# A graph network kernel: row tables cleared by ScalarE, a normalisation that runs further ahead of its message layer, and an output release that waits one store sooner

### What is the reference?

```python
h = jnp.maximum(_layernorm(x, axis=-1), 0.0)
x = x + _L0_gnn_ref(h, edge_index, W1, b1, W2, b2)       # hypergraph block, two convolutions
h = jnp.maximum(_layernorm(x, axis=-1), 0.0)
x = x + _L1_gnn_ref(edge_index, h, ...)                  # three layers of the following
# h = x @ W
# agg = segment_sum(h[src] * dinv[src] * dinv[dst], dst) + dinv * dinv * h
# x = batch_norm(relu(agg + b)) * gamma + beta
```

### Which lines change?

Five parts. The memset of `slots.g` on GpSimd at the start is gone; ScalarE writes the same zeros as a Copy of a broadcast column, after its loop in the second n stage. The norm's lead over the sums goes from 5 pairs to 7, and its small tables from 4 buffers to 8. The scaling of a group (`apply`) comes one turn later than the root it reads (p - 2 for p - 1). The first job sizes are 2, 2, 4 for 4, 4. In `finish_rows` the completion of store c - 3 (before: c - 4) is awaited ahead of load c.

```diff
@@ hyperedges_to_nodes, scalar
                 if stage == 1:
+                    rows = net.nothing[:, 0:1].broadcast_to([P, CT * AW])
+                    nc.scalar.activation(tables.slots.g[:, :, :].rearrange("p t f -> p (t f)"), rows, ACT.Copy)
                     tables.roots(act)
@@ SlotTables.constants
-        nc.gpsimd.memset(slots.g[:, :, :], 0.0)
@@ Norm
-NORM_LAG = 5
-NORM_SIZES = [4, 4] + [8] * 23
+NORM_LAG = 7
+NORM_RING = 8
+NORM_SIZES = [2, 2, 4] + [8] * 23
...
-        self.total, self.spread = ([sb(f"{n}{k}", [P, 8]) for k in range(4)] for n in ("total", "spread"))
+        self.total, self.spread = ([sb(f"{n}{k}", [P, 8]) for k in range(NORM_RING)] for n in ("total", "spread"))
...
         if late:
-            for n in self.starting(p - 1):
+            for n in self.starting(p - 2):
                 apply(n)
@@ finish_rows, sync
-                for c in range(NC + 4):
+                for c in range(NC + 3):
                     if 2 <= c < NC + 2:
                         store(c - 2)
-                    if 4 <= c:
-                        pass_chunk(c - 4)
+                    if 3 <= c:
+                        pass_chunk(c - 3)
                     if c < NC:
                         load(c)
```

More of the change, by code:

```diff
@@ L1695, in centre @@
             _, edges, at, _ = self.jobs[n]
-            total = self.total[n % 4][:, 0:size]
+            total = self.total[n % NORM_RING][:, 0:size]
             if edges:
@@ L1709, in variance @@
             dve.wait_ge(m.sq_ready.sem, m.sq_ready.at(n + 1))
-            nc.vector.tensor_reduce(self.spread[n % 4][:, 0:size], self.square[n % 3][:, 0:size, :], AX.X, ALU.add).then_inc(m.root_in.sem, 1)
+            nc.vector.tensor_reduce(self.spread[n % NORM_RING][:, 0:size], self.square[n % 3][:, 0:size, :], AX.X, ALU.add).then_inc(m.root_in.sem, 1)
         def apply(n):
             rows, part, size = self.part(n)
-            edges, spread = self.jobs[n][1], self.spread[n % 4][:, 0:size]
+            edges, spread = self.jobs[n][1], self.spread[n % NORM_RING][:, 0:size]
             dve.wait_ge(m.root_out.sem, m.root_out.at(n + 1))
@@ L1739, in scalar @@
             size = self.jobs[n][3]
-            spread = self.spread[n % 4][:, 0:size]
+            spread = self.spread[n % NORM_RING][:, 0:size]
             act.wait_ge(m.root_in.sem, m.root_in.at(n + 1))
```

### What did one profiled run look like?

One profiled execution on the slowest core, in us unless ns is written; L12 is line 12 of the kernel. 1 busy time (PEld: TensorE's weight loads), 2 busy tenths in 40 slices (PEclk: granted clock), 3 DMA queues, 4 the chain that ended last, 5 costly groups with the idle time before them and its releaser, 6 DMA issues. The chain is left out here.

```text
span 2118.1 us, 27602 instructions
## 1 busy us (share of the span) xinstructions
PE 1434.7 (68%) x7560; PEld 1000.0 (47%) x7560; DVE 1226.7 (58%) x2797; ACT 915.8 (43%) x2323; POOL 1141.0 (54%) x1100
## 2 busy tenths in 40 slices
PE   1887201027888882788888899999799999333331
PEld 0444101023444441676767677777577777222220
DVE  5877633327999993676677344444455554554441
ACT  1999000003888884344444244444334443222220
POOL 4000033533788786777730477771077775277675
PEclk9999655555888886899899899999899999555555
DMA  6993112116888874433320377777456665799993
GB/s 160 331 408 145 23 19 22 19 19 188 268 262 267 271 249 149 104 49 47 47 36 21 98 191 186 185 189 182 142 176 218 209 206 167 271 330 336 328 322 119
DMA packets 191785, 368.37 MB, mean 174 GB/s; under 512 B 101854, under 2 KB 116069, under 8 KB 188071
## 3 DMA queue, kind: packets, MB, share of 16 engines
q1 hardware_dynamic: 134708, 333.40, 48.1%
q0 software_dynamic: 36768, 23.08, 7.3%
q10 hardware_dynamic: 20179, 10.35, 1.8%
HBM read 191.61 MB, written 212.40 MB: 191 GB/s over the span
## 5 line engine op out<-in xcount | busy, mean ns | idle before, releaser
L1805 POOL DMA_INDIRECT slot_s<-slot_rows,slot_from_i x392 | 396.2, 1011 | 304.1 <-POOLq L1792 185.2
L1304 POOL DMA_INDIRECT slot_g<-node_floats,slot_node_i x198 | 250.7, 1266 | 97.4 <-issue 64.0
L1956 PE MATMUL p_sums<-p_hot,slot_s 128*66 128x256 f32 x784 | 248.5, 400 | 65.9 <-DVE p_hot L1848 63.8
L2181 POOL DMA_INDIRECT out<-slot_g,slot_node_i x198 | 197.7, 998 | 125.1 <-SPq L2098 66.3
L1957 PE MATMUL p_sums<-ident,slot_g 128*66 128x128 f32 x1176 | 232.7, 281 | 0.0
L1801 POOL DMA_INDIRECT slot_s<-node_floats,slot_src_i x196 | 191.9, 979 | 68.7 <-issue 59.4
L1860 DVE TENSOR_TENSOR slot_g<-p_r,slot_share 128x128 f32<-128x128 f32 x297 | 86.6, 292 | 230.3 <-ACT p_r L1913 230.2
L2135 PE MATMUL fr_ps<-ident,slot_s 128*128 128x128 f32 x392 | 96.2, 428 | 173.4 <-ACT slot_s L2123 173.4
L1905 ACT ACTIVATE p_turn<-p_sums 66x512 f32<-66x512 f32 x196 | 116.4, 594 | 203.4 <-PE p_sums L1957 203.4
L1957 PEld LDWEIGHTS p_sums<-ident,slot_g 128*66 128x66 f32 x1176 | 162.7, 143 | 67.5 <-issue 10.9
L1967 PEld LDWEIGHTS p_prod<-slot_slot_w,p_turn 66*128 66x128 f32 x1188 | 171.5, 200 | 48.4 <-issue 45.9
(11 more groups left out here) (436 smaller groups left out, 3136.6 us busy)
## 6 DMA issues: line engine op xcount, KB each, us to landing
p_z<-z_units SPq DMA_DIRECT2D x98, 512.0 KB, 4.6
z_units<-p_z SPq DMA_DIRECT2D x98, 512.0 KB, 3.1
node_floats<-zero SPq DMA_DIRECT2D x21, 1232.0 KB, 31.9
node_floats<-slot_s SPq DMA_DIRECT2D x49, 528.0 KB, 4.9
slot_s<-node_floats SPq DMA_DIRECT2D x49, 528.0 KB, 6.8
slot_s<-x_rows SPq DMA_DIRECT2D x49, 512.0 KB
z_units<-ds_z SPq DMA_DIRECT2D x49, 512.0 KB
slot_s<-z_units SPq DMA_DIRECT2D x49, 512.0 KB, 5.3
```

The costliest lines, as they stand in the source:

```text
L1304: pool.indirect_dma_start(out=slots.g[:, n, :], out_offset=None, in_=net.rows[:, :], in_offset=bass.IndirectOffsetOnAxis(ap=slots.node_i[: ...
L1805: pool.indirect_dma_start(out=slots.s[:, t, 0:GW], out_offset=None, in_=table[:, :], in_offset=bass.IndirectOffsetOnAxis(ap=slots.from_i[: ...
L1956: nc.tensor.matmul(view[:, j, :, :], slots.s[:, 2 * p + j, :], hot[p % HOTS][:, j, :, :], start=True, stop=False)
L2181: pool.indirect_dma_start(out=out[:, :], out_offset=bass.IndirectOffsetOnAxis(ap=slots.node_i[:, n:n + 1], axis=0), in_=slots.g[:, n, 0:F] ...
```

### How long did it take before?

| what | value |
|---|---|
| time, median of 3 runs | 2134.66 us (2127.3 to 2135.53) |
| the profiled execution | 2119.84 us, span 2118.1 us |
| ScalarE busy, 100 to 140 us (`count_nodes`) | 39.13 us of 40 |
| DMA share, 140:180 and 180:220 us | 0.93 and 0.00 |
| ScalarE in the second n stage | index copy at 429.18 us, then 27.09 us idle, root at 456.48 us |
| first message layer, first and last pair summed by TensorE | 852.36 and 1172.83 us |
| TensorE there: busy and granted clock, 860 to 1000 us | 117.46 us of 140, 0.91 |
| a pair at the end of that layer, where no norm job is left (gram to gram, L1976) | 1167.06 to 1169.48 us |
| gathers of that layer (L1801), 196 | first 835.1, last 1085.5 us |
| last whole chunk's store issued in `finish_rows` | 2077.96 us |

### What happened to the run time?

Change in run time: -3.3%.

The changed kernel takes 2060.44 us (2056.24 to 2064.57) against 2130.98 us (2125.94 to 2135.53) in the same comparison: ratio 0.9669, 95% interval 0.9634 to 0.9705. The profiled execution took 2056.24 us, with a span of 2054.3 us for 2118.1 us before: 63.8 us less. The table places these 63.8 us; the medians are 70.5 us apart, and the rest is not placed.

What follows compares the result with a forecast made beforehand. The prediction saw three stages with a limit each: counting's late start, VectorE's pace in the first message layer, GpSimd's release in the last stage. Its terms, -12 - 53 + 6 - 5 = -64, gave 2073 us, range 2052 to 2102.

Steps and rivals of the forecast that it cites:

- the pace: First message layer: scaling one turn later takes 97 pairs from 3.3 to 2.75 us a pair, 53 us less.
- a later first pair: First message layer: the first pair must wait for the gathers of eight pairs, about 6 us more.
- three near limits: First message layer, per pair: VectorE's own work about 2.55 us, gathers every 2.55 us, TensorE 2.42 us without norm left.
- The allowance: First message layer: three limits so close do not overlap ideally and norm work is lumpier, so 2.75 us a pair.
- counting starts 11.8 us sooner: Counting: without GpSimd's 10.98 us memset the VectorE instruction of 12.07 us shortens (its like takes 0.26), about 11.8 us less.
- The transfers of counting: Counting: its transfers are over before 180 us and hide nothing.
- Writing the zeros on ScalarE: Before the root: the new clearing, at most some 15 us, fits into ScalarE's 27.09 us of idle time.
- four scatters, 5 us: Last stage: GpSimd is released one chunk earlier, four scatters of 1.28 us, 5 us less at the end.
- The strongest way to the other side: Last stage: stores land late under load, every load is held 1.5 us (+73), ending near 2146 us; no chance given.
- 5.3 us there: Last stage: chunks come every 5.3 us and the awaited store lands in 3.9 us, so the wait costs little.

### Why was the prediction right?

**What made the kernel faster.** The main cause is that VectorE no longer stands behind a square root. In the first message layer VectorE was the limit: it had 77.6 us of waits for ScalarE's root, which ScalarE took in program order behind its other work of the same turn. Scaling a group one turn later removed these waits, and the layer, from its first gather to the sums of the fixed rows, fell from 342.4 to 292.4 us. With only the scaling moved back, and all else of the change kept, the wait was 76.4 us again, that stretch was 346.5 us, and the kernel took 2112.78 us for 2060.44 us. Of the 63.8 us between the two profiled spans, 50.0 us are this; 11.0 us are the memset, 6.7 us the release in the last stage, and 3.9 us were given back in between.

**The message layer.** The forecast took the pace from 3.3 to 2.75 us a pair, 53 us less, and charged 6 us for a later first pair, net 47. Measured are 57.6 us less from the first to the last pair's sums (319.8 to 262.2 us), 7.5 us more before the first, and 50.0 us less in all. The pace fell from 3.30 to 2.70 us.

**What limits it now.** The forecast had three near limits, VectorE's own work and the gathers at 2.55 us a pair each and TensorE at 2.42 us, and allowed 0.2 us because such limits do not overlap ideally. That step was wrong for the gathers: they come every 2.70 us (263.7 us for 195 steps of a tile), 5% slower than before (250.4 us). In the changed kernel they set the pace: VectorE waits 42.8 us for gathered rows, and the layer ends 28.7 us behind the last gather, for 92.0 us before. So the pace was met with a reason that the forecast did not have, which is luck in part. The allowance itself is not refuted: with a lead of five pairs VectorE had no wait for gathered rows from 965 to 1086 us, TensorE waited for VectorE once in four pairs, and the pace was 2.69 us all the same. How fast the layer would go with quicker gathers was not tried.

**The lead of seven pairs.** It bought nothing. With a lead of five and the later scaling the kernel took 2056.91 us. There TensorE waited 23.3 us for groups that were scaled in the very turn that sums them, and the first pair came 6.6 us sooner after the first gather; the two cancel, 292.3 us of layer for 292.4 us. The prediction charged the lead with its cost at the start and did not ask what it would give.

**The memset.** The forecast was that without GpSimd's 10.98 us memset one VectorE instruction falls from 12.07 to 0.26 us and counting starts 11.8 us sooner; measured are 11.0 us. The term was 0.8 us too large because the instruction lasts 1.15 us in the changed kernel; in the three further kernels without the memset it lasted 0.31 or 0.32 us, and ScalarE started 11.5 us sooner than before. With the clearing back on GpSimd it lasted 12.07 us again and the kernel took 2072.54 us. It began 0.42 us ahead of the memset before the change and ended 0.67 us behind it. The Trainium skill, on "SBUF — State Buffer", section "Who interferes with whom", says that GpSimd and VectorE have a pair of ports in common which one instruction holds for its whole length, and that a tensor_scalar of VectorE may enter the mode that needs it; the trace agrees in that the two do not run side by side, 12.07 us beside the long memset and 1.15 us without it. That VectorE's instruction, which started first, ended last fits with its having been held itself, though no run shows that: when it started at 29.67 us in the kernel before, GpSimd was in a row of short instructions that ran on into the memset without a gap.

```profile
29.50 0.34 POOL L1055 IOTA st_pos<- 98x256 f32 x1
29.80 0.34 POOL L1057 IOTA st_base<- 98x256 f32 x1
30.09 10.98 POOL L1059 MEMSET slot_g<- 128x13068 f32 x1
```

The transfers of counting, over before 180 us, hid none of the gain.

**The clearing on ScalarE.** Writing the zeros on ScalarE was put at some 15 us at most, in 27.09 us of idle time; it took 11.09 us and left 16.00 us.

**The last stage.** Letting GpSimd scatter one chunk sooner was put at four scatters, 5 us; 6.7 us were measured behind the last whole store, and with the release put back alone the 6.7 us were lost again. The strongest way to the other side, stores that land late and hold every load, did not come: the store landed in 4.3 us at the median, SyncE waited for one only once, 2.7 us, and the loads came every 5.6 us, as before the change. The forecast had read 5.3 us there, which changes nothing in its step.

**The sum.** The terms came to 64 us, and the two profiled spans differ by 63.8 us. So close a match is luck: the pace gave 4.6 us more than its term and the last stage 1.7 us more, while counting gave 1 us less, the first pair cost 1.5 us more, and 3.9 us in the stages between were not in the sum. Taken off the 2134.66 us known then, 64 us give 2071 us and not the 2073 us of the forecast; the median came out at 2060.44 us, within the range of 2052 to 2102 us.

### What carries over to other kernels?

When an engine at its limit waits for a small result of an engine with idle time, look at the order of work in the turn: reading the result one turn later was worth 54 us of 346 us here (346.5 to 292.4 us). Then ask what comes next, and expect the gain to end at the next limit, here the gathers, with the handing over between VectorE and TensorE close behind; a lead of seven pairs gave nothing over one of five. When a short instruction of VectorE lasts as long as its neighbour on GpSimd, try whether one of the two can move to where an engine is idle.

### What did the runs show of the hardware that was not expected?

The gathers of the layer became slower when VectorE stopped waiting: 250.4 us from first to last before and 252.3 us with the scaling moved back, but 263.7 us with the change and 262.0 us with a lead of five. Their idle time between two is the same 59.4 us in all four; the instructions themselves are longer, kernel before and kernel after (busy us, mean ns, idle before):

```profile
L1801 POOL DMA_INDIRECT slot_s<-node_floats,slot_src_i x196 | 191.9, 979 | 68.7 <-issue 59.4 <-POOLq L1293 9.3
```
```profile
L1803 POOL DMA_INDIRECT slot_s<-node_floats,slot_src_i x196 | 205.2, 1047 | 68.7 <-issue 59.4 <-POOLq L1294 9.3
```

The Trainium skill, "SBUF — State Buffer", section "SBUF: two separate sides", describes that GpSimd can't write descriptors while VectorE holds the common ports. The two timelines side by side show that 60 of the 196 gathers took more than 1.05 us with the change (median 1.008 us) and 56 with a lead of five, for 23 before and 28 with the scaling moved back. Of those that ran beside VectorE's last copy for a scaled group of eight source tiles, 19 of 21 and 20 of 22 were among the long ones, but only 4 of 17 and 5 of 17 in the two kernels that wait for the root. So the copy alone does not make a gather long, and the common ports stay a likely reason and not a shown one.

TensorE's granted clock in the layer went from 0.93 and 0.88 of full speed to 0.98 and 1.00 (the upper level, 2.4 GHz) in the stretches from 860 to 1060 us, as its busy time there rose from 168.8 to 183.8 us of 200. With the scaling moved back it was 0.90 and 0.88. It followed what the change did to VectorE's waits; what part of the pace it is itself worth was not taken apart.
